# Graph network: the sum ahead of the rectifier in the relation pass moves from VectorE to TensorE

## The edit

The buffer `feat` and VectorE's addition are gone. TensorE multiplies the gathered part by the identity into a new PSUM tile `p_feat` (two of them, taken in turn), and then the own part, broadcast over the slots, into the same tile; ScalarE rectifies from PSUM. TensorE's order is `features(0)`, and then for each q `gates(q)`, `features(q + 1)`. VectorE waits for the landed rows of chunk q at the head of `scores(q)`. A wait on `relu_ready` keeps TensorE from writing a tile that ScalarE hasn't read.

```diff
--- before.py
+++ after.py
@@ -2007,7 +2007,7 @@
 
 
 
-    AHEAD, LATE = 1, 2
+    AHEAD, LATE, FEATS = 1, 2, 2
     S = part.slots
     with ExitStack() as ctx:
         m = Mem(nc, ctx)
@@ -2016,13 +2016,14 @@
         own = m.sb("own", [P, RING, OROW])
 
         is_t = m.sb("is_t", [P, 3, RING, S], I32)
-        feat, relu = m.sb("feat", [P, RING, S, D]), m.sb("relu", [P, RING, S, D])
+        relu = m.sb("relu", [P, RING, S, D])
         score = m.sb("score", [P, RING, S, AW])
         e = m.sb("e", [P, RING, S + 1])
         gate, th = m.sb("gate", [P, RING, S, D]), m.sb("th", [P, RING, S, D])
         value = m.sb("value", [P, RING, S, D])
         msg = m.sb("msg", [P, RING, S + 1, AW])
         p_gate = [m.ps(f"p_gate{z}", [P, S, D]) for z in range(2)]
+        p_feat = [m.ps(f"p_feat{z}", [P, S, D]) for z in range(2)]
         chunk_sum = m.sb("chunk_sum", [P, 2, AW])
         own_in = [m.sem(f"own_in{q}") for q in range(RING)]
         own_free = [m.sem(f"own_free{q}") for q in range(RING)]
@@ -2123,14 +2124,6 @@
                     dve.sem_inc(codes_used, 1)
                     ts.link(nc.vector.tensor_tensor(is_t[:, 2, :, :], is_t[:, 0, :, :], is_t[:, 1, :, :], ALU.mult))
 
-                def features(q):
-                    z = q % 2
-                    dve.wait_ge(r.landed[q], i * (16 * S) + 16 * S)
-                    dve.wait_ge(own_in[q], i * 16 + 16)
-                    nc.vector.tensor_tensor(feat[:, q, :, :], r.got[:, q, :, 0:D],
-                                            bc(own[:, q, 0:D].unsqueeze(1), [P, S, D]), ALU.add)\
-                        .then_inc(feat_ready, 1)
-
                 def own_part(q, t):
 
                     ins = nc.vector.copy_predicated(gate[:, q, :, :],
@@ -2145,9 +2138,11 @@
                 def scores(q):
                     blk = bass.ds(b[q], 1)
                     ts.add(nc.vector.tensor_copy(e[:, q, S:S + 1], top[:, blk]))
+                    dve.wait_ge(r.landed[q], i * (16 * S) + 16 * S)
+                    dve.wait_ge(own_in[q], i * 16 + 16)
                     ts.add(nc.vector.tensor_tensor(score[:, q, :, D], r.got[:, q, :, D],
                                                    bc(own[:, q, D:AW], [P, S]), ALU.add))
-                    dve.wait_ge(relu_ready, at_chunk(q))
+                    dve.wait_ge(relu_ready, at_chunk(q) + FEATS)
                     return ts.add(nc.vector.tensor_tensor(score[:, q, :, 0:D], relu[:, q, :, :],
                                                           bc(k.att_a99[:, :].unsqueeze(1), [P, S, D]), ALU.mult))
 
@@ -2190,7 +2185,6 @@
                     return own_part(q, 0)
 
                 types()
-                features(0)
                 accumulate(RING - 2, -2)
                 dve.reg_mov(regs[RING], regs[RING - 1])
                 dve.wait_ge(r.meta_in, i * 16 + 16)
@@ -2206,8 +2200,6 @@
                 parts(RING - 1, -1)
                 for q in range(RING):
                     nxt = q + 1 < RING
-                    if nxt:
-                        features(q + 1)
                     n_s = scores(q)
                     if nxt:
                         n0 = own_start(q + 1)
@@ -2247,6 +2239,7 @@
             act.wait_ge(start, 5)
             act.sem_inc(value_ready, AHEAD)
             act.sem_inc(th_ready, AHEAD)
+            act.sem_inc(relu_ready, FEATS)
             one_block(nc, act)
             with act.Fori(0, n) as i:
                 def first_types(q):
@@ -2258,7 +2251,7 @@
 
                 def relus(q):
                     act.wait_ge(feat_ready, i * RING + q + 1)
-                    nc.scalar.activation(relu[:, q, :, :], feat[:, q, :, :], ACT.Relu).then_inc(relu_ready, 1)
+                    nc.scalar.activation(relu[:, q, :, :], p_feat[q % 2][:, :, :], ACT.Relu).then_inc(relu_ready, 1)
 
                 def weights(q):
                     z = q % 2
@@ -2301,8 +2294,20 @@
                     nc.tensor.matmul(p_gate[z][:, :, :], k.ident[:, :], gate[:, q, :, :], start=False, stop=True)\
                         .then_inc(gate_ready, 1)
 
+                def features(q):
+                    z = q % 2
+                    pe.wait_ge(r.landed[q], i * (16 * S) + 16 * S)
+                    pe.wait_ge(own_in[q], i * 16 + 16)
+                    pe.wait_ge(relu_ready, i * RING + (q - 1 + FEATS))
+                    nc.tensor.matmul(p_feat[z][:, :, :], k.ident[:, :], r.got[:, q, :, 0:D], start=True, stop=False)
+                    nc.tensor.matmul(p_feat[z][:, :, :], k.ident[:, :], bc(own[:, q, 0:D].unsqueeze(1), [P, S, D]),
+                                     start=False, stop=True).then_inc(feat_ready, 1)
+
+                features(0)
                 for q in range(RING):
                     gates(q)
+                    if q + 1 < RING:
+                        features(q + 1)
 
 
 def rel_close(nc, k, h, state, x, out):
```

## What the kernel has to compute

```python
hs, hd = h[src], h[dst]
cat = jnp.concatenate([hd, hs], axis=-1)
gate_logit = sum(jnp.where((etype == i)[:, None], cat @ r[i], 0.0) for i in range(4))
gate = jax.nn.sigmoid(gate_logit)
att_feat = jax.nn.leaky_relu(cat @ Wa_w.T + Wa_b)
a_sc = jnp.sum(att_feat * a[0], axis=-1)
att_n = softmax of a_sc over the edges of each dst
h_N = jax.ops.segment_sum(hs * (att_n[:, None] * gate), dst, num_segments=12500)
out = leaky_relu(jnp.concatenate([h, h_N], axis=-1) @ lin_w.T + lin_b)
```

## The kernel as it stood

| | |
|---|---|
| median of 3 runs | 12816.62 us (12816.59 to 12832.85) |
| span of the profiled execution | 12836.8 us |
| GpSimd busy over the span | 8577.9 us (67%) |
| VectorE busy | 6219.7 us (48%) |
| TensorE busy | 2045.9 us (16%) |
| ScalarE busy | 1599.0 us (12%) |
| relation pass, 4 slots | from about 10400 to 12486 us |
| granted TensorE clock there | 0.50 of full speed |

### One profiled run, no edit

How to read it: one execution, slowest core, us unless ns; L and a number is a source line. 1 busy time by engine, 2 the same in 40 slices (tenths; PEclk the granted TensorE clock), 3 DMA queues, 4 the chain that set the end, 5 groups by cost and what they waited for, 6 DMA issues and landing times. The chain is left out here.

```text
span 12836.8 us, 105365 instructions
## 1 busy us (share of the span) xinstructions
PE 2045.9 (16%) x7272; PEld 1361.4 (11%) x7272; DVE 6219.7 (48%) x20547; ACT 1599.0 (12%) x5545; POOL 8577.9 (67%) x8805
## 2 busy tenths in 40 slices
PE   8910000000001000000000000002111123333334
PEld 6710000000000000000000000001000012222223
DVE  9967333333353555444444444322222247777765
ACT  0000000000001000000000000001000024444443
POOL 0047377677756777777677777677777757777775
PEclk9985555555555555555555555555555555555555
DMA  0011144433311222222112111112222224444442
GB/s 11 0 44 29 11 27 27 26 29 29 28 20 28 34 33 34 34 34 35 24 28 30 29 29 29 25 32 69 51 51 51 51 76 108 108 107 108 108 102 62
DMA packets 1005636, 574.61 MB, mean 45 GB/s; under 512 B 756955, under 2 KB 854764, under 8 KB 1005082
## 3 DMA queue, kind: packets, MB, share of 16 engines
q0 software_dynamic: 307520, 409.04, 20.3%
q1 hardware_dynamic: 579939, 100.82, 4.7%
q10 hardware_dynamic: 118000, 63.24, 1.7%
HBM read 485.98 MB, written 86.35 MB: 45 GB/s over the span
## 5 line engine op out<-in xcount | busy, mean ns | idle before, releaser
L977 POOL DMA_INDIRECT got<-gat_tab,list x3280 | 3125.2, 953 | 1157.4 <-issue 974.0
L977 POOL DMA_INDIRECT got<-rel_tab,list x1640 | 1637.5, 998 | 655.7 <-issue 451.9
L977 POOL DMA_INDIRECT got<-h_tab,list x1640 | 1566.9, 955 | 732.5 <-issue 492.5
L977 POOL DMA_INDIRECT got<-gcn_tab,list x1640 | 1560.8, 952 | 575.6 <-issue 492.7
L1778 DVE TENSOR_REDUCE chunk_sum<-got 128x64 f32<-128x256 f32 (+1 forms) x436 | 239.6, 550 | 1443.4 <-DMA got<-gcn_tab,list 1311.1
L1074 DVE TENSOR_TENSOR prod<-got,h 128x256 f32<-128x256 f32 (+1 forms) x436 | 179.2, 411 | 1282.2 <-DMA got<-h_tab,list 1088.8
L2299 PE MATMUL p_gate<-got,ident 128*128 128x256 f32 (+1 forms) x872 | 510.5, 689 | 1378.5 <-DVE gate L2136 1373.9
L1467 DVE COPY e<-top 128x4 f32 (+1 forms) x872 | 186.6, 214 | 1111.5 <-DMA got<-gat_tab,list 872.3
L1712 PE MATMUL p_t<-ident,hg 128*128 128x128 f32 x98 | 24.6, 429 | 3979.6 <-DVEq L1590 2014.5
L1643 ACT ACTIVATE p<-e 128x20 f32<-128x20 f32 (+3 forms) x872 | 185.4, 213 | 3652.6 <-DVE e L1486 3502.7
L323 PE MATMUL counts<-xh 125*128 125x98 bf16 x3400 | 602.9, 356 | 49.2 <-DVE xh L275 49.2
(11 more groups left out here) (467 smaller groups left out, 7945.5 us busy)
## 6 DMA issues: line engine op xcount, KB each, us to landing
own<-own_tab SPq DMA_DIRECT2D x436, 160.5 KB, 2.4
got<-gat_tab,list POOLq DMA_INDIRECT x3280
rel_tab<-rows ACTq DMA_DIRECT2D x98, 386.0 KB, 2.9
got<-h_tab,list POOLq DMA_INDIRECT x1640
got<-gcn_tab,list POOLq DMA_INDIRECT x1640
got<-rel_tab,list POOLq DMA_INDIRECT x1640
own_tab<-own ACTq DMA_DIRECT2D x98, 160.5 KB, 3.4
chunks_dst<-rows_dst SPq DMA_DIRECT2D x480, 4.5 KB
```

Source lines behind the costliest of these rows:

```text
L977: pool.indirect_dma_start(r.got[:, q, j, :], None, table, at(r.lists[s][:, c, j:j + 1]))\
```

## Expected

GpSimd's issuing of row gathers was taken to bound the relation pass; 9 us from shorter gathers and a few us from the short pass summed to about 13 us, giving 12804 us, between 12768 and 12824.

## Timing with the edit

The kernel now needs 0.59% less time.

The changed kernel took 12744.66 us (median of 4 runs, 12740.94 to 12747.71) against 12817.51 us for the kernel before: a ratio of 0.9941, 95% interval 0.9927 to 0.9955. That is 73 us faster. The forecast was 12804 us, in a range of 12768 to 12824.

A forecast was written before the change was run, and what follows sets the result against it.

The forecast's parts named there:

- GpSimd's gathers bound the pass, and the 180 us of VectorE's additions are off the path.: Relation pass: GpSimd's issuing of row gathers sets the pace, and nothing of the 180 us taken from VectorE lies on the path.
- TensorE has room for two more matmuls, and the longer path to the rectifier doesn't bind.: Relation pass, per chunk: TensorE goes from 2.3 to 4.6 of 5.2 us; landed rows to rectifier from 0.4 to 2.3 us.
- The strongest way to the other side: Relation pass: the longer path to the rectifier delays the messages, 0.9 us in each of 96 turns, making 12900 us.
- If these 49 ns follow VectorE's 3.8 us per chunk, taking 0.43 away gives 5.6 ns, for 1640 gathers 9 us.: Relation-pass gathers take 1001 ns against 952 in the convolution pass; less VectorE work per chunk shortens them, 9 us in all.
- A few us from the short pass, "where VectorE may be the limit".: Short pass of 52 chunks: VectorE may be the limit there, so the change gives a few us more.
- If all stretching of the gathers went, the time would be about 12740.: Gathers of the relation pass: the case that all their stretching by VectorE's work goes, for a total of about 12740 us.

## Afterwards

### Why the prediction was too cautious

**The main cause.** The change made the kernel 73 us faster (12817.51 to 12744.66 us), for 13 forecast, because it moved VectorE's waits, and at most in small part because work went to TensorE. With the sum left on VectorE and only its place in the order changed as the change has it, directly ahead of the scores and behind the read of the block numbers, the kernel before was 63 us faster, 12778.77 for 12841.32 us. With the 180 us of additions put back on VectorE in the changed kernel, unused, 62 us of gain stayed, 12779.15 for 12841.32. About 10 us are left for the sum being on TensorE, which the intervals of the totals (some 20 us to either side) don't part from nothing; between the traces of the changed kernel and the one with the order alone the relation pass differs by 7 us.

**What the new order does, first.** GpSimd sets the pace in the relation pass, one gather after another at 945 ns and a pause of 0.30 us. A gather that begins while VectorE runs a large instruction with two or more SBUF inputs is held up for the rest of that instruction less 0.13 to 0.15 us: 192 of 192 gathers that began in the product for the messages were. Which gathers are hit hangs on where VectorE's sequence falls, and this sequence starts again at each wait. Before the change it started from the landed rows of the next chunk (322.4 us of waiting in 1400), and now from the rectified tile of the same chunk (326.2 us). The gathers of the pass over chunks of 4 slots were 86.3 us longer than 945 ns each in sum and are now 43.6; seven pauses that were 0.83 us longer than the usual went too, and the pass took 48.5 us less. That the number of SBUF inputs is what counts was shown in two ways. In the kernel before with the three predicated copies of a chunk replaced by one-input reductions of nearly the same length, which leaves out the choice of the own gate part, a gather that began at the same point of the reduction took 948 ns and not 1056, and the kernel 12775.62 us for 12836.65. And in another pass an instruction of 1.13 us that writes 938 numbers a partition, but reads one of its inputs from PSUM, left six gathers of six at 944 ns. That the new places are better ones than the old is no work of the change's plan: nothing foretold it, and another shift, by one small instruction, made the gathers 15.6 us longer in sum.

**And second.** In the short pass over chunks of 2 slots the lists are loaded behind the block numbers, and the sum for chunk 0, which waited for landed rows, stood ahead of VectorE's read of these numbers. Without it the pass took 163.3 us in place of 179.6. Moving only this sum behind the read, with reductions in place of the copies and the sum still on VectorE, gave 166.8 for 178.6 us.

Point by point:

- **GpSimd's gathers bound the pass, and the 180 us of VectorE's additions are off the path.** Right. GpSimd is busy 457 us of 600 after the change as before it, and with the additions back on VectorE 62 of the 73 us of gain stayed.
- **TensorE has room for two more matmuls, and the longer path to the rectifier doesn't bind.** Right. TensorE is busy 364 us of 600, before 237: 3.2 us of a chunk, in place of the 4.6 forecast, in the main because its granted clock rose from 0.50 to 0.71 in the stretch from 10600 to 12000 us. VectorE waits 1.2 us per chunk for the rectified tile without a cost to the gathers. The strongest way to the other side, messages late by 1.9 us and a total of 12900 us, did not come: the gathers' pauses put down to VectorE fell from 28.0 to 4.9 us in 1400.
- **"If these 49 ns follow VectorE's 3.8 us per chunk, taking 0.43 away gives 5.6 ns, for 1640 gathers 9 us."** This is the step that failed. The 49 ns, by which a gather of the relation pass is longer than one of the convolution pass, were read as a slowing in proportion to VectorE's busy time. They come of a mean of gathers of 945 ns and of gathers crossed by a two-input instruction (1079 ns), so they change with the places of these instructions and not with their sum. The term measured 26 ns (998 to 972), 43 us in place of 9. The removed additions themselves held up only 19 gathers of the 4-slot pass by 4.7 us in all. The timeline had shown it, had two of its gathers, of 1.01 and 1.15 us, been set beside what VectorE ran when they began. The attention steps had shown it as well: there VectorE is busy for 0.48 of the time, in the convolution for 0.24, and the gathers take 953 and 952 ns; in proportion those of the attention steps would have been near 977, an estimate from these shares and the 49 ns.
- **A few us from the short pass, "where VectorE may be the limit".** It gave 16 us, and nearly all by the order of a wait: with that order and the sum still on VectorE the short pass took 164.8 us, and 163.3 with the sum on TensorE, for 179.6 before.
- **"If all stretching of the gathers went, the time would be about 12740."** The time came out there, by another sum: half of the stretching went (43 us), the short pass gave 16 and the pauses 6, and about 7 us are not explained. That the total met this figure is chance.

What stays open: the seven long pauses. They come every 13 turns, 1.13 us long in the kernel before and up to 1.66 in the kernel with one small instruction more, in all four kernels that keep the sum of chunk q + 1 ahead of the scores of chunk q on VectorE and in none of the other four, and no run shows what makes them. Open too is why a gather that begins just behind the start of a VectorE instruction, or in the short update of the state, often escapes. The range was too narrow because it was built on the proportional term alone: positions can't be reckoned in advance from a mean. Even from the places in a trace the next ones could not be told: one small instruction more ahead of the copies, reckoned to help by some 30 us, gave 12846.63 us for 12836.65, with gathers 15.6 us longer in sum.

### What to carry to other kernels

When GpSimd issues the gathers that set the pace, list the gathers that are longer than the shortest and look at what VectorE runs at their start: large instructions with two SBUF inputs there cost about their remaining length each, one-input ones nothing, so an instruction's form and place matter more than VectorE's busy share. A change that moves a wait shifts all of this at once, for better or worse; try the order of waits alone before moving work between engines. Keep waits for landed data behind the reads and credits that let the next turn's lists be loaded.

### What the runs showed of the hardware

- A gather of 945 ns is held up by a large VectorE instruction with two SBUF inputs that is running when it begins, and by a second one that follows without a gap: 1.54 us for 0.95 in the case shown. The "SBUF — State Buffer" page of the Trainium skill, section "SBUF: two separate sides", describes the shared port pair as an exclusive lock that whoever starts first has for the whole instruction. By this rule the traces agree in that the delay grows with the rest of the instruction, 0.20 us where 0.33 us were left; but the 24 gathers that began less than 45 ns behind the start of an addition were not held up, and it was the addition that took longer, 0.49 us on average in these 24 cases for the usual 0.42. A reduction, with one input, delayed 1 gather of 157; an addition with one of its two inputs in PSUM, 0 of 6.
- TensorE's granted clock, 0.50 of full speed (1.2 of 2.4 GHz) throughout the relation pass before, rose to 0.66 to 0.73 on average after the change: TensorE was busy 237 us of 600 before, and 364 us of 600 after, and its matmul of the gate went from a mean of 714 to 576 ns. No gather waits for TensorE, and with the sum left on VectorE and the order changed the clock stayed at 0.50 and that mean at 703 ns, yet 63 of the 73 us came: at most the rest can be the clock's.
